# First stage of a fused two-layer kernel: expert products, dots and row scalings dealt out over the eight recurrent steps, dots of eight rows at a time

## The edit

The dots of a group were 16 instructions, each a product with its sum for one row, and were slipped between the small dependent operations of `norm_threads` and `norm_mixture`. They become, for eight rows at a time, one product (`multiply`, the query broadcast over the rows) and one sum (`add_columns`). For the first group of a round the four operations lie in steps 0, 1 and 2, two of them inside `norm_threads`; for the second group all four lie after step 5, and `norm_mixture` has nothing slipped in. The choice of expert rows (`expert_rows`) moves from after step 5 to after step 6, `add_half` from before `norm_mixture` to after step 5, and gelu and weights of the second group to the end of the round. On TensorE the sums of each group are cut: 8 matmuls at the end of the round and 8 in step 1 of the next for the first group, and 4, 4 and 8 in steps 2, 3 and 4 for the second. ScalarE's row scalings are redistributed to match. No data shape and no other operation changes.

```diff
-            def add_up(m, mp, half, e):
+            def add_up(m, mp, half, e, lo, hi):
 
                 g = 2 * half + e
-                if not e and (half or at_least(m, 1)):
+                if not e and not lo and (half or at_least(m, 1)):
                     pe.wait_ge(half_added, 2 * m + half)
-                for j in range(GS):
+                for j in range(lo, hi):
                     if j % 4 == 0:
                         pe.wait_ge(up_scaled, SLOTS * m + g * GS + j + 4)
                     x = pe.matmul(S[0][:, 0:P], ident[:, :], rows[:, g * GS + j, P:2 * P],
-                                  start=(e == 0 and j == 0), stop=(e == 1 and j == GS - 1))
-                x.then_inc(group_upped, 1)
+                                  start=(e == 0 and j == 0), stop=(e == 1 and j == GS - 1), skip_group_check=True)
+                if hi == GS:
+                    x.then_inc(group_upped, 1)
...
                     window_queries(n, par)
+                if before:
+                    add_up(*before, 0, 8, GS)
                 if gru:
                     gru_turn(n, 1)
...
                     window_scores(n)
                 if before:
-                    add_up(*before, 1)
+                    add_up(*before, 1, 0, 4)
                 if gru:
                     gru_turn(n, 2)
...
                 if mixing:
                     mix(n - 1, odd)
+                if before:
+                    add_up(*before, 1, 4, 8)
                 if gru:
                     gru_turn(n, 3)
                     gru_step(n, 4, par)
+                if before:
+                    add_up(*before, 1, 8, GS)
                 if inputs:
                     turn_x(n + 1, (r + 1) % 4)
                 if mixing:
...
                 if inputs:
                     gate_inputs(n + 1, 0, odd)
                 if now:
-                    add_up(*now, 0)
+                    add_up(*now, 0, 0, 8)
                 if gru:
                     gru_turn(n, 7)
...
                 if gru:
                     gru_gates(n, 0)
-                second(8, 9)
+                second(0, 1)
                 if gru:
                     gru_new(n, 0)
-                second(9, 11)
+                second(1, 3)
                 if gru:
                     gru_keep(n, 0, par)
-                second(11, 13)
+                second(3, 7)
                 if gru:
                     gru_gates(n, 1)
-                second(13, 14)
+                second(7, 8)
                 if gru:
                     gru_new(n, 1)
-                second(14, GS)
+                second(8, 10)
                 if gru:
                     gru_keep(n, 1, par)
                     window_queries(n)
+                second(10, 13)
+                if gru:
                     gru_gates(n, 2)
...
                 if gru:
                     gru_gates(n, 3)
+                second(13, 14)
+                if gru:
                     gru_new(n, 3)
-                first(0, 2)
+                second(14, GS)
                 if gru:
                     gru_keep(n, 3, par)
                     window_exp(n)
                     gru_gates(n, 4)
-                first(2, 3)
+                first(0, 1)
                 if gru:
                     gru_new(n, 4)
...
                 if gru:
                     gru_keep(n, 4, par)
-                if now:
-                    gelu(now[0], 2 * now[2] + 1)
-                if gru:
                     window_probs(n)
                 if inputs:
                     keep_rows(n + 1, odd)
-                first(3, 7)
+                first(1, 4)
                 if gru:
                     gru_gates(n, 5)
-                first(7, 8)
+                first(4, 5)
                 if gru:
                     gru_new(n, 5)
-                first(8, 10)
+                first(5, 6)
...
                 if mixing:
                     key_queries(n - 1)
-                first(10, 12)
                 if gru:
                     window_turn(n)
                     gru_gates(n, 6)
-                first(12, 13)
+                first(6, 7)
                 if gru:
                     gru_new(n, 6)
-                first(13, 15)
+                first(7, 9)
                 if gru:
                     gru_keep(n, 6, par)
                     window_rows(n)
+                first(9, 12)
+                if gru:
+                    gru_gates(n, 7)
+                first(12, 13)
+                if gru:
+                    gru_new(n, 7)
+                first(13, 15)
+                if gru:
+                    gru_keep(n, 7, par)
                 first(15, GS)
-                third(0, 3)
-                if gru:
-                    gru_gates(n, 7)
-                third(3, 4)
-                if gru:
-                    gru_new(n, 7)
-                third(4, 6)
-                if gru:
-                    gru_keep(n, 7, par)
-                third(6, 8)
+                if now:
+                    gelu(now[0], 2 * now[2] + 1)
...
-            def down(m, g, mp, js):
-
-                if js[0] == 0:
+            def multiply(m, g, mp, i):
+
+                if i == 0:
                     dve.wait_ge(rows_in[g], 16 * GS * (m + 1))
                     dve.wait_ge(fm_in, 16 * (m + 1))
-                for j in js:
-                    row = rows[:, g * GS + j, 0:P]
-                    own.mark(V.tensor_tensor_reduce(row, row, q_of(fm[mp]), 1.0, 0.0, ALU.mult, ALU.add,
-                                                    xd[:, g * GS + j:g * GS + j + 1]))
+                x = rows[:, g * GS + 8 * i:g * GS + 8 * i + 8, 0:P]
+                own.mark(V.tensor_tensor(x, x, q_of(fm[mp]).unsqueeze(1).to_broadcast([P, 8, P]), ALU.mult))
+
+            def add_columns(m, g, i):
+                cut = slice(g * GS + 8 * i, g * GS + 8 * i + 8)
+                own.mark(V.tensor_reduce(xd[:, cut], rows[:, cut, 0:P], AX, ALU.add))
...
-                at = [0, 0]
-
-                def dot(e):
-
-                    if not now or at[e] == GS:
+                done = [0]
+
+                def dots():
+
+                    if not now or done[0] == 2:
                         return 0
-                    down(m, 2 * half + e, mp, range(at[e], at[e] + 1))
-                    at[e] += 1
+                    done[0] += 1
+                    if done[0] == 1:
+                        own.wait_lag(1)
+                        add_columns(m, 2 * half, 0)
+                    else:
+                        multiply(m, 2 * half, mp, 1)
                     return 1
 
-                def rest(e, upto=GS):
-
-                    while now and at[e] < upto:
-                        dot(e)
-
                 if gru:
                     gru_step(n, 0)
-                rest(0, 2)
+                if now:
+                    multiply(m, 2 * half, mp, 0)
                 if topk:
                     key_tops(n - 2, 2)
                     key_tops(n - 2, 3)
                 if gru:
                     gru_step(n, 1)
                 if mixing:
-                    norm_threads(n - 1, inputs, lambda: dot(0))
+                    norm_threads(n - 1, inputs, dots)
                 elif inputs:
                     moments_of_emb(n + 1)
-                rest(0)
+                if now and not done[0]:
+                    own.wait()
+                    add_columns(m, 2 * half, 0)
+                    multiply(m, 2 * half, mp, 1)
                 if gru:
                     gru_step(n, 2)
                 if now:
+                    own.wait()
+                    add_columns(m, 2 * half, 1)
                     gelu_in_(m, 2 * half)
...
                     weigh(m, 2 * half, mp)
                 if gru:
                     gru_step(n, 3)
+                if mixing:
+                    norm_mixture(n - 1, odd, None)
+                if inputs:
+                    make_x(n + 1, (r + 1) % 4)
+                if gru:
+                    window_inv(n)
+                    gru_step(n, 4)
+                if topk:
+                    best_pairs(n - 2)
+                if gru:
+                    gru_step(n, 5)
                 if before:
                     add_half(*before)
-                if mixing:
-                    norm_mixture(n - 1, odd, lambda: dot(1))
-                rest(1)
-                if inputs:
-                    make_x(n + 1, (r + 1) % 4)
-                if gru:
-                    window_inv(n)
-                    gru_step(n, 4)
+                if now:
+                    multiply(m, 2 * half + 1, mp, 0)
+                    multiply(m, 2 * half + 1, mp, 1)
+                    own.wait_lag(1)
+                    add_columns(m, 2 * half + 1, 0)
+                    own.wait_lag(1)
+                    add_columns(m, 2 * half + 1, 1)
+                if gru:
+                    gru_step(n, 6)
+                if topk:
+                    expert_rows(n - 2, par)
```

(60 more changed lines are left out.)

## The computation

```python
# four GRU threads, 512 steps one after the other
def step(h, xt):
    gh = einsum('kij,kbj->kbi', whh, h) + bhh
    r = sigmoid(xr + hr); z = sigmoid(xz + hz)
    n = tanh(xn + r * hn)
    return (1 - z) * n + z * h
# windowed attention beside it, both mixed into a thread and normed
thr = layer_norm(einsum(w_beat, concat(gru_out, attn_out)) + x)
out = layer_norm(einsum('ij,btj->bti', w_mix, merged(thr)) + x)
# expert feed-forward: 8 heads x 8 best of 16384 experts for each token
x = einsum('nd,nhkd->nhk', q_tok, w_down[indices])     # 64 dots of 128 for each token
vals = gelu(x) * softmax(best_s)
out = einsum('nhk,nhkd->nd', vals, w_up[indices])      # 64 scaled rows, summed
```

## Baseline

| | |
|---|---|
| time, median of 3 runs | 7616.08 us (7608.62 to 7625.15) |
| the profiled execution's own time | 7613.29 us |
| its span in the profile | 7611.5 us |
| VectorE (DVE) busy, whole span | 6154.3 us (81%) |
| TensorE (PE) busy, whole span | 6333.2 us (83%) |
| VectorE busy in 300 to 3700 us | 2732.93 of 3400 us |
| TensorE busy there, granted clock | 2749.34 us, 0.91 |
| ScalarE (ACT), GpSimd (POOL) busy there | 1645.86 us, 1949.92 us |
| recurrent steps of VectorE there | 467, so 7.28 us each |
| there: VectorE waits for the gates of a step (from ScalarE, and at the loop's turn) | 348.6 us + 29.1 us |
| there: VectorE waits for the tanh of the gelu | 51.9 us |

### Profiler output for the unedited kernel

How to read it: one execution, slowest core, us unless ns; L and a number is a source line. 1 busy time by engine, 2 the same in 40 slices (tenths; PEclk the granted TensorE clock), 3 DMA queues, 4 the chain that set the end, 5 groups by cost and what they waited for, 6 DMA issues and landing times.

```text
span 7611.5 us, 146168 instructions
## 1 busy us (share of the span) xinstructions
PE 6333.2 (83%) x43408; PEld 4240.3 (56%) x43408; DVE 6154.3 (81%) x27701; ACT 3793.4 (50%) x11186; POOL 4237.5 (56%) x4365
## 2 busy tenths in 40 slices
PE   7888878878888888787236899999999999999999
PEld 3444444444444444444224676677676776776766
DVE  6888887887888878888324699999999999999886
ACT  3445444444444444454223565565555555565542
POOL 1655555555555555556677766666666666764000
PEclk9999999989999999998667999999999999999985
DMA  1322322323323232233333322232222222322000
GB/s 50 89 84 83 88 79 86 88 76 88 86 79 89 81 86 86 79 89 88 105 107 102 100 85 85 83 88 78 80 83 81 83 82 82 92 79 62 4 3 2
DMA packets 255364, 597.81 MB, mean 79 GB/s; under 512 B 73513, under 2 KB 120749, under 8 KB 254385
## 3 DMA queue, kind: packets, MB, share of 16 engines
q0 software_dynamic: 198656, 541.33, 24.9%
q1 hardware_dynamic: 55856, 46.42, 1.9%
HBM read 568.59 MB, written 18.87 MB: 77 GB/s over the span
## 4 chain that ended last, share of the span: by engine, by line
DVE 19%; PE 16%; issue 9%; POOL 5%; ACT 1%; DVEq 0%; DMA 0%; SPq 0%; ACTq 0%; POOLq 0%
POOL rows L1437 4%; DVE rows L1874 4%; DVE f_s L1821 3%; PE SA L1509 3%; PE FO L1577 3%; DVE top_b L1828 3%; DVE f_s L1829 2%; PE AO L1518 2%; PE U L1604 2%; PE FT L1532 2%; PE AT L1532 1%; PE SF L1565 1%; DVE top_a L1816 1%; DVE a_nmax L1810 1%; DVE f_p L1838 1%
## 5 line engine op out<-in xcount | busy, mean ns | idle before, releaser
L1437 POOL DMA_INDIRECT rows<-experts_dram,fm x2048 | 2017.7, 985 | 955.0 <-issue 593.7
L435 POOL DMA_INDIRECT rows<-experts_dram,fm_of x2048 | 1965.4, 960 | 666.2 <-issue 621.0
L1661 ACT ACTIVATE a_p<-SA,a_nmax 128x512 f32<-128x512 f32 x512 | 352.5, 689 | 1274.1 <-DVE a_nmax L1810 1274.1
L1604 PEld LDWEIGHTS U<-rows,ident 128*128 128x128 f32 x4096 | 594.5, 216 | 451.2 <-issue 272.3
L1874 DVE CUSTOM_DVE_ANT_0 rows<-rows,fm 128x128 f32<-128x128 f32 x2048 | 593.5, 345 | 292.5 <-DMA rows<-experts_dram,fm 282.7
L1604 PE MATMUL U<-rows,ident 128*128 128x128 f32 x4096 | 621.5, 302 | 213.6 <-ACT rows L1702 208.9
L762 ACT ACTIVATE rows<-rows,val 128x128 f32<-128x128 f32 x2048 | 710.4, 398 | 1.8 <-DVE val L1043 1.8
L1702 ACT ACTIVATE rows<-rows,val 128x128 f32<-128x128 f32 x2048 | 647.0, 394 | 7.1 <-DVE val L1894 6.9
L1509 PE MATMUL SA<-k_t_seq,q_t_seq 64*128 64x512 f32 x1024 | 614.6, 682 | 38.0 <-ACT a_p L1661 20.5
L1565 PE MATMUL SF<-k_f_seq,q_f_seq 64*128 64x512 f32 x1024 | 642.6, 711 | 0.3 <-ACT f_e L1677 0.2
L1028 DVE CUSTOM_DVE_ANT_0 rows<-rows,fm_of 128x128 f32<-128x128 f32 x2048 | 559.1, 281 | 48.9 <-DMA rows<-experts_dram,fm_of 48.9
(11 more groups left out here) (242 smaller groups left out, 14299.5 us busy)
## 6 DMA issues: line engine op xcount, KB each, us to landing
rows<-experts_dram,fm_of POOLq DMA_INDIRECT x2048
rows<-experts_dram,fm POOLq DMA_INDIRECT x2048
mid<-rec_of SPq DMA_DIRECT2D x64, 192.0 KB, 2.1
fm_of<-mid SPq DMA_DIRECT2D x32, 192.0 KB, 2.5
pe_rows<-pe_dram SPq DMA_DIRECT2D x64, 64.0 KB, 1.8
fm<-mid SPq DMA_DIRECT2D x32, 128.0 KB
out<-h_mid_seq SPq DMA_DIRECT2D x64, 64.0 KB
hidden<-fm_of SPq DMA_DIRECT2D x32, 64.0 KB
```

The costliest lines, as they stand in the source:

```text
L435: pool.indirect_dma_start(out=rows[:, j, :], out_offset=None, in_=d["experts"], in_offset=bass.IndirectOffsetOnAxis(ap=idx_of(fm[mp])[:, j ...
L1437: pool.indirect_dma_start(out=rows[:, j, :], out_offset=None, in_=d["experts"], in_offset=bass.IndirectOffsetOnAxis(ap=fm[:, q, P + j:P + ...
L1604: m = pe.matmul(U[:, 0:P], ident[:, :], rows[:, j, P:2 * P], start=(j == 0), stop=(j == SLOTS - 1), skip_group_check=True)
```

## Forecast, written ahead of the run

The prediction took VectorE as the fullest engine in the first stage's loop through TensorE, ScalarE and VectorE. 5.8 - 7.4 + 0.8 = -0.8 us a round, about -50 us over some 62 rounds, gave 7566 us, range 7480 to 7660.

## Measured

Change in run time: +0.95%.

| | before | changed |
|---|---|---|
| time, median of 3 runs each | 7616.08 us (7608.62 to 7625.15) | 7687.91 us (7684.78 to 7694.6) |
| ratio to before | | 1.0095, 95% interval 1.0072 to 1.0118 |
| span of the profiled execution | 7611.5 us | 7686.1 us |
| VectorE busy, instructions | 6154.3 us, 27701 | 6438.2 us, 24117 |
| first to last GRU step on VectorE | 32.9 to 3577.0 us | 32.9 to 3650.6 us |

The change made the kernel slower by about 72 us, and all of it lies in the first stage: its last step starts 73.6 us later, and what follows that start takes 4034.5 us before (7611.5 - 3577.0) and 4035.5 us after.

What follows compares the result with a forecast made beforehand.

Steps and rivals of the forecast that it cites:

- The work added: VectorE, first stage: eight long operations for 32 dots, +2.5 us, and 28 uncovered norm operations, +3.3: +5.8 us a round.
- The idle time given back: VectorE's waits for gates and gelu in the first stage: nearly all 7.4 us a round filled by moved work.
- the term: New VectorE waits in the first stage after the change, put at 0.8 us a round.
- strongest way to the other side: Clock still falls, step 5 waits, 2.2 us idle left: +0.6 us a round, 7655 us; chance of slower 0.26.
- the forecast sign: First stage gets faster: -0.8 us a round, about -50 us in all; chance of faster 0.62.

## Looking back

### Why the prediction was wrong

**The main cause.** The kernel became 72 us slower because the dots in their new form cost VectorE more than the idle time that the dealing let it use. The two halves of the change were run apart. The dealing, which moves sums, row scalings and VectorE's other work to other steps, with the old fused dots took 7559.89 us against 7613.42 us for the kernel before, so it gains 54 us; the new dots without the dealing took 7923.38 us, 310 us more than before; put on top of the dealing they cost 128 us (7687.91 - 7559.89). The dealing hides more than half of what the new dots cost, since it places half of them right before step 6, where VectorE waited 5.56 us a round in the kernel with the dealing alone.

**The work added: right.** The prediction put it at 5.8 us a round: 32 dots of 0.21 us become eight operations of about 1.15 us (+2.5), and 28 small dependent operations of the norms lose the dots that ran while they waited for each other, 0.12 us each (+3.3). Measured, a round of VectorE without its waits went from 49.06 us (56.36 less 6.49 at the starts of steps and 0.81 for the gelu) to 54.77 us (57.52 less 2.59 and 0.16 at the turn), +5.7 us. A long operation took 1.13 us. The mixture's norm took 8.37 us with 16 dots in it, which is 5.0 us without their 3.4 us, and 7.14 us bare: 2.1 of the 3.3 us. The norm of the threads, up to its last small operation, took 3.45 us with 12 dots (2.5 us) in it and takes 4.45 us with two long operations (2.3 us), which makes the other 1.2 us. The mixture's norm in the kernel before, its first and its last line:

```profile
2032.69 0.29 DVE L949 BATCH_NORM_STATS2 stats_m<-S 128x6 f32<-128x128 f32 x1
...
2041.06 0.34 DVE L961 TENSOR_SCALAR rec_of<-rec_of,mv_m,rstd_m 128x128 f32<-128x128 f32 x1
```

Splitting product and sum means that every element passes VectorE twice, at 1.13 us for 1024 of them, where the fused dot read each row once; what it saves is 56 of the profile's instructions a round, since a fused dot is recorded as two. The Trainium skill, "VectorE: DVE Perf Modes", section "Rules for kernel authors", advises not to fuse chained operations for speed but to have fewer of them. The trace disagrees for this case: instructions fell from 27701 to 24117 and busy time rose from 6154.3 to 6438.2 us.

**The idle time given back: the step that failed.** The prediction had nearly all of the 7.4 us of waits a round filled, with 0.8 us of new ones. The 7.4 us were there to be filled (7.30 us a round measured); but after the change VectorE still waited 2.75 us a round, more than three times the term. This alone turns the sum: 5.7 - 7.30 + 2.75 = +1.15 us a round, and over 64 rounds that is the 73.6 us measured for the stage. Two things make up the leftover:

- *TensorE's clock in steps 4 and 5.* The prediction hoped that sums placed in TensorE's gap of step 4 would keep the clock up. They shortened the gap from 6.6 us to about 3 us as forecast, but the granted clock fell all the same (0.62 in the nine microseconds behind a gap of 2.67 us in one round, 0.81 behind one of 3.16 us in another, so the length of the gap alone does not decide it), TensorE was late with the turn of step 5, and VectorE waited 1.70 us a round for the gates of step 6. With matmuls of no use filling the gap, the clock stayed at 1.00 in the first of these rounds, the wait fell to 0.43 us a round, and the kernel took 7604.76 us: 83 us less, and slightly less than before (ratio 0.9987, interval 0.9977 to 0.9996). This was the prediction's own strongest way to the other side, put at 7655 us and, in its first half, right.
- *The turn of the hardware loop.* The prediction left it out. VectorE needs some 3 us to come round the loop. Before, it arrived early and waited anyway for the gates, which TensorE's sums and TensorE's own turn held up; at the turn looked at it started 0.28 us after them. With weights moved to the end of the round and the sums there halved it arrives last, and at the turn looked at it started 3.12 us after the gates. Its waits at the turn make 0.93 us a round (0.77 before the first operation, 0.16 before a later one). A round at a turn took 2.27 us more than the others before (58.06 against 55.79) and 4.46 us more after (60.87 against 56.41). With 5 turns of the loop instead of 12 the changed kernel took 7657.84 us, 30 us less.

**The scale.** The prediction took a round for 58.2 us, from steps counted over a stretch that reached 123 us past the stage's last step; it was 56.36 us. Waits were divided by the right number of rounds, so this did not decide the sign. With the clock held the sum would have had the forecast sign at about a quarter of the size: a round of 56.13 us, 0.23 us under before, in the kernel with the gap filled. The prediction also called VectorE the fullest engine; by its own rows TensorE was busier (2749.34 against 2732.93 of 3400 us), and its lateness, the 1.70 us above, is the larger part of what the sum had too small.

**What was not run.** The share of the longer operations (2.4 us by the trace) and that of the uncovered small ones (3.3 us) were not separated by a run of their own. Why the clock fell in 20 of 52 rounds even with the gap filled, and why TensorE's own idle time at a turn grew, stays open.

### What to carry to other kernels

Long dependent chains of small operations are places where other work of the same engine runs at less than half its price (a dot of 0.21 us between two small operations added 0.09 us here), so taking that work out of them costs more than its own length shows; price the bare chain from a stretch where it already runs bare. Work added to the fullest engine pays only in the stretch where that engine waits, and what ends that wait must be looked at after the change, too: here it was the clock of another engine, and then the engine's own loop turn. Fewer instructions are not less work if each element passes the engine twice.

### What the runs showed of the hardware

- The turn of the hardware loop cost VectorE some 3 us (gates done at 2050.44, first operation at 2053.56 us), with another 0.7 us on average (8.8 us at 12 turns) before a later instruction of the same step. In the kernel before, where VectorE reached the turn early, all but 0.28 us of it lay behind another wait. TensorE idled at its turns too, 1.79 us on average before and 3.29 us after, against 0.30 us at the same place in other rounds.
- TensorE's granted clock fell behind gaps much shorter than the 6.7 us seen before: 0.62 on average over 1681 to 1690 us, a stretch that had idle pieces of 2.67 and 1.14 us ahead of and in it. With the first piece cut to 0.59 us the same work ran at 1.00, the higher of the two levels. Behind a gap of 3.16 us, in another round, it was 0.81.
- An operation of one to five columns that waits for the one right before it adds 0.19 to 0.20 us to VectorE's time, but only 0.07 us when an independent operation runs between the two. The Trainium skill, "VectorE: DVE Perf Modes", section "The DRAIN you can't avoid", has a semaphore after each of a chain of copies cost nothing; for operations this small the rows disagree.
